# Transposed halves of the last two chunks: made twice on TensorE, or kept in HBM between their two uses

**Profiler page.** The page is one execution under the profiler, slowest core; times in us unless marked ns, Lnnn a source line. Parts: engine busy times, 40 slices in busy tenths (PEclk is TensorE's granted clock), DMA queues, the critical chain, the costliest instruction groups (busy, mean ns, idle before and its releaser), DMA issues.

```text
span 731.1 us, 12315 instructions
## 1 busy us (share of the span) xinstructions
PE 707.3 (97%) x4407; PEld 446.3 (61%) x4407; DVE 420.1 (57%) x772; ACT 436.4 (60%) x594; POOL 168.6 (23%) x173
## 2 busy tenths in 40 slices
PE   8999979999999999999999999999999999999994
PEld 7677733333333333333378788887777777778883
DVE  2899873464646465464666534673333333444896
ACT  3554479999999999999945553111222222332256
POOL 0526020211000000000006651144233233206740
PEclk9999989999999999999999999999999999999998
DMA  8144958665767586574349116019955555425663
GB/s 313 64 152 153 203 165 239 110 114 97 125 103 122 84 135 97 105 111 91 99 90 360 57 58 216 1 35 369 356 162 172 164 159 167 145 87 150 195 217 145
DMA packets 56493, 109.47 MB, mean 150 GB/s; under 512 B 11568, under 2 KB 21424, under 8 KB 56432
## 3 DMA queue, kind: packets, MB, share of 16 engines
q1 hardware_dynamic: 40736, 70.89, 40.1%
q0 software_dynamic: 7216, 23.86, 10.9%
q10 hardware_dynamic: 8480, 13.91, 5.1%
HBM read 72.19 MB, written 31.98 MB: 142 GB/s over the span
## 4 chain that ended last, share of the span: by engine, by line
PE 78%; ACT 8%; issue 5%; DVE 5%; DMA 3%; POOL 1%; ACTq 0%; DVEq 0%; POOLq 0%
PE out_ps L932 14%; PE ring L915 12%; PE bank L1780 11%; PE bank L1651 9%; PE acc L481 9%; ACT prob L800 6%; PE bank L1790 6%; PE bank L1611 5%; PE bank L1696 4%; PE bank L1761 3%; DMA w<-in_w_qkv 2%; DVE rows L1546 1%; PE bank L1634 1%; DVE stats L1375 1%; DMA x_g<-x_scratch,table 1%
## 5 line engine op out<-in xcount | busy, mean ns | idle before, releaser
L800 ACT ACTIVATE prob<-ring 128x1024 f32<-128x1024 f32 (+1 forms) x320 | 266.2, 1031 | 3.1 <-PE ring L915 3.1
L932 PE MATMUL out_ps<-prob,v_st 128*32 128x512 f32 (+3 forms) x1536 | 157.8, 498 | 0.3 <-DVE prob L891 0.3
L915 PEld LDWEIGHTS ring<-q_st,k_st 64*128 64x128 f32 x768 | 66.9, 187 | 131.2 <-ACT prob L800 88.8
L891 DVE TENSOR_TENSOR prob<-prob,cap 128x256 f32<-128x256 f32 (+1 forms) x192 | 96.8, 518 | 70.7 <-ACT prob L800 68.8
L915 PE MATMUL ring<-q_st,k_st 64*128 64x512 f32 (+3 forms) x768 | 131.8, 412 | 3.4 <-POOL k_st L419 1.6
L1780 PE MATMUL bank<-w_all,x_t 128*128 x376 | 91.6, 386 | 0.0
L1321 ACT ACTIVATE gate<-bank 128x128 f32<-128x128 f32 x47 | 13.0, 277 | 101.4 <-PE bank L1780 101.4
L1780 PEld LDWEIGHTS bank<-w_all,x_t 128*128 128x128 f32 x376 | 67.7, 190 | 9.0
L1167 POOL DMA_INDIRECT x_g<-x_scratch,table x47 | 44.6, 948 | 96.3 <-PE bank L1761 94.6
L1524 DVE TENSOR_TENSOR acts<-bank,gate 128x128 f32<-128x128 f32 x47 | 13.7, 291 | 77.5 <-ACT gate L1321 77.5
L932 PEld LDWEIGHTS out_ps<-prob,v_st 128*32 128x32 f32 x1536 | 33.5, 108 | 39.6 <-issue 27.5
(11 more groups left out here) (235 smaller groups left out, 1135.0 us busy)
## 6 DMA issues: line engine op xcount, KB each, us to landing
y_scratch<-y ACTq DMA_DIRECT2D x47, 256.0 KB, 2.5
q_scratch<-parts SPq DMA_DIRECT2D x32, 256.0 KB, 3.4
q_st<-q_scratch SPq DMA_DIRECT2D x32, 256.0 KB
w_all<-in_w_gate_up SPq DMA_DIRECT2D x16, 512.0 KB, 8.7
k_st<-k_scratch SPq DMA_DIRECT2D x96, 64.0 KB
q_st<-q_scratch SPq DMA_DIRECT2D x32, 128.0 KB
rows<-in_x SPq DMA_DIRECT2D x4, 1024.0 KB, 10.7
o_c<-o_t SPq DMA_DIRECT2D x64, 64.0 KB, 3.8
```

Of the source, the lines that this page charges most:

```text
L800: nc.scalar.activation(prob_view(kt, j, a, b), score_view(ring[n % 3], kt, half, j), ACT.Exp, scale=SCALE).then_inc(expd, 1)
L891: nc.vector.tensor_tensor(diag, diag, cap[:].unsqueeze(1).to_broadcast([P, heads, P]), ALU.min).then_inc(masked, 1)
L915: last = nc.tensor.matmul(view[:, 2 * z + jj if j is None else z, :], k_st[parity][rows, kt * P:(kt + 1) * P], q_st[parity][rows, jj, a:b] ...
L932: last = nc.tensor.matmul(out_ps[VW * h:VW * (h + 1), a:b], v_st[g % 2][:, kt, :], prob_of(kt)[:, h, a - first_of(kt):b - first_of(kt)], s ...
```

**Starting point.**

| | before |
|---|---|
| median of 3 runs | 732.39 us |
| lowest, highest | 731.98, 734.89 us |
| the profiled execution's own time | 733.25 us |
| its span | 731.1 us |
| mean granted clock of TensorE | 0.989 |
| PE (TensorE) busy | 707.3 us, 97% of the span |
| ACT (ScalarE) busy | 436.4 us, 60% |
| DVE (VectorE) busy | 420.1 us, 57% |
| POOL (GpSimd) busy | 168.6 us, 23% |
| DMA | 109.47 MB, mean 150 GB/s |
| chain that ended last | PE 78%, ACT 8%, issue 5%, DVE 5%, DMA 3% |

**Computes.**

```python
def _moe_forward(x, gate_w, w_gate_up, w_down, shared_w_gate_up, shared_w_down):
    x2 = x.reshape(-1, orig_shape[-1])
    gu_s = x2 @ shared_w_gate_up.T
    g_s, u_s = jnp.split(gu_s, 2, axis=-1)
    shared_out = jax.nn.silu(g_s) * u_s @ shared_w_down.T
    ...
    gu = jnp.einsum('th,eih->eti', x2, w_gate_up)
    g, u = jnp.split(gu, 2, axis=-1)
    act = jax.nn.silu(g) * u
    out_e = jnp.einsum('eti,ehi->eth', act, w_down)
    moe_out = jnp.einsum('eth,te->th', out_e, combine)
    return (moe_out + shared_out).reshape(orig_shape)
...
x = _layernorm(x + _L0_attn_ref(x, ...), axis=-1)
x = _layernorm(x + _L0_ffn_ref(x, ...), axis=-1)
```

**Modification.**

`turn_late` and the two copies of its result go. Once chunk 2 (then 3) is split, the SyncE queue stores its high and its low half into a scratch in HBM, 1 MB each, four in all; the load of the first wave of experts waits until they have landed. Four loads of 1 MB bring the halves back into `late_hi` and `late_lo`, each issued when slot tiles 37, 39, 41 and 43 have gone through the down product; the shared expert of the last chunks waits for all four. The rest of the diff hands the scratch tensor through.

```diff
--- before.py
+++ after.py
@@ -964,7 +964,7 @@
     return dict(sync=sync, scalar=scalar, gpsimd=gpsimd, vector=vector, tensor=tensor), ended, first, first_loaded, load_x, spread_inverse, stage_sums
 
 
-def transform(nc, ins, out, x_s, y_s, ident, small, place, a_hi, a_lo, wo_hi, wo_lo, w_gate, fold, eps, rows, o_c, d_c, d_x, staged,
+def transform(nc, ins, out, x_s, y_s, l_s, ident, small, place, a_hi, a_lo, wo_hi, wo_lo, w_gate, fold, eps, rows, o_c, d_c, d_x, staged,
               inverted, inverse_in, x_in, attention, ended, load_x, spread_inverse, stage_sums):
 
 
@@ -974,7 +974,6 @@
         DEPTH = 4
         LAST_PAIR = BATCH * KC - 1
         HALF_CHUNKS = CHUNKS // 2
-        LATE_TURNS = HALF_CHUNKS * TILES
 
         stats, moments, spread, scale, offset, slots, weights, table, owner = small
 
@@ -1036,7 +1035,7 @@
         count_ps = bank[6][:, T * EXPERTS:(T + 1) * EXPERTS]
         table_ps = bank[6][:, (T + 1) * EXPERTS:(T + 1) * EXPERTS + 2 * SLOT_TILES]
         sums_ps = bank[2:6]
-        x_ps, gu_ps, act_ps, late_ps, y_ps = bank[6:8], bank[0:2], bank[2], bank[3], bank[4:6]
+        x_ps, gu_ps, act_ps, y_ps = bank[6:8], bank[0:2], bank[2], bank[4:6]
 
         sw_in = [sem(f"sw_in{p}") for p in range(SHARED)]
         sw_high, sw_split, divided = sem("sw_high"), sem("sw_split"), sem("divided_last")
@@ -1056,17 +1055,17 @@
         gathered, stored = [sem(f"gathered{j}") for j in range(DEPTH)], [sem(f"stored{j}") for j in range(DEPTH)]
         x_turned, x_kept, e_gated, e_silued, e_acted, act_turned, act_kept, e_downed, y_kept = [
             sem(n) for n in ("x_turned", "x_kept", "e_gated", "e_silued", "e_acted", "act_turned", "act_kept", "e_downed", "y_kept")]
-        late_turned, late_high, late_low = sem("late_turned"), sem("late_high"), sem("late_low")
+        late_out, late_in = sem("late_out"), sem("late_in")
         returned = [sem(f"returned{t}") for t in range(T)]
         weighted, normed_last, finished = sem("weighted"), sem("normed_last"), sem("finished")
         block = c.enter_context(nc.Block())
 
 
 
-        LATE_FROM = 38
+        LATE_FROM = 37
 
         FIRST_ROWS = 7
-        assert SLOT_TILES - LATE_FROM > LATE_TURNS
+        assert SLOT_TILES > LATE_FROM + 2 * (2 * HALF_CHUNKS - 1)
 
         def halves_of(n):
             return (t_hi[n], t_lo[n]) if n < HALF_CHUNKS else (late_hi[n - HALF_CHUNKS], late_lo[n - HALF_CHUNKS])
@@ -1097,8 +1096,14 @@
                 sp.wait_ge(normed, (n + 1) * TILES)
                 sp.dma_start(x_s[n * CHUNK:(n + 1) * CHUNK, :].rearrange("(t p) d -> p t d", p=P),
                              rows[:, n * TILES:(n + 1) * TILES, :]).then_inc(rows_out, DMA)
+            for n in range(HALF_CHUNKS, CHUNKS):
+
+                sp.wait_ge(turned_low, (n + 1) * TILES)
+                for part, src in enumerate((t_hi[n], t_lo[n])):
+                    sp.dma_start(l_s[n - HALF_CHUNKS, part].rearrange("p (k t) -> p k t", k=KC), src.bitcast(F32)).then_inc(late_out, DMA)
 
             sp.wait_ge(logit_made, CHUNKS)
+            sp.wait_ge(late_out, 2 * HALF_CHUNKS * DMA)
             load_experts(0)
 
             sp.wait_ge(routed, 1)
@@ -1106,6 +1111,12 @@
 
             sp.wait_ge(upped, HALF_CHUNKS * SHARED)
             load_experts(2)
+            for j in range(2 * HALF_CHUNKS):
+                n, part = divmod(j, 2)
+
+                sp.wait_ge(e_downed, LATE_FROM + 2 * j)
+                sp.dma_start((late_hi, late_lo)[part][n][:].bitcast(F32), l_s[n, part].rearrange("p (k t) -> p k t", k=KC)
+                             ).then_inc(late_in, DMA)
             for t in range(T):
 
                 sp.wait_ge(*((normed, T + t + 1) if t < T - 1 else (normed_last, 1)))
@@ -1307,13 +1318,6 @@
                 if tile >= 2:
                     act.wait_ge(e_gated, tile - 1)
                 nc.scalar.activation(x_t[b][:], x_ps[b][:].rearrange("p (k t) -> p k t", k=KC), ACT.Copy).then_inc(x_kept, 1)
-
-                if LATE_FROM < tile <= LATE_FROM + LATE_TURNS:
-                    n, t = divmod(tile - LATE_FROM - 1, TILES)
-
-                    act.wait_ge(late_turned, tile - LATE_FROM)
-                    nc.scalar.activation(late_hi[n][:, :, t * P:(t + 1) * P], late_ps[:].rearrange("p (k t) -> p k t", k=KC),
-                                         ACT.Copy).then_inc(late_high, 1)
 
                 act.wait_ge(e_gated, tile + 1)
                 if tile >= 2:
@@ -1527,13 +1531,6 @@
 
                 dve.wait_ge(act_turned, tile + 1)
                 nc.vector.tensor_copy(acts_t[b][:], act_ps[:, b * P:(b + 1) * P]).then_inc(act_kept, 1)
-                if LATE_FROM <= tile < LATE_FROM + LATE_TURNS:
-                    n, t = divmod(tile - LATE_FROM, TILES)
-                    cols = slice(t * P, (t + 1) * P)
-
-                    dve.wait_ge(late_high, tile - LATE_FROM + 1)
-                    tt(late_lo[n][:, :, cols], late_ps[:].rearrange("p (k t) -> p k t", k=KC), late_hi[n][:, :, cols], ALU.subtract
-                       ).then_inc(late_low, 1)
             keep_result(SLOT_TILES - 1)
 
             def weigh_in(t):
@@ -1659,7 +1656,7 @@
                 if u == 0:
                     pe.wait_ge(added, T - 1)
                 elif u == HALF_CHUNKS * SHARED:
-                    pe.wait_ge(late_low, LATE_TURNS)
+                    pe.wait_ge(late_in, 2 * HALF_CHUNKS * DMA)
                     pe.wait_ge(e_acted, SLOT_TILES - 1)
                 else:
                     pe.wait_ge(silued, u)
@@ -1793,15 +1790,6 @@
             def owner_of(tile):
                 return pe.value_load(owner[0:1, tile:tile + 1], min_val=0, max_val=EXPERTS - 1)
 
-            def turn_late(i):
-                t = HALF_CHUNKS * TILES + i
-                if i >= 1:
-
-                    pe.wait_ge(late_low, i)
-                for k in range(KC):
-                    last = nc.tensor.transpose(late_ps[:, k * P:(k + 1) * P], rows[:, t, k * P:(k + 1) * P], ident[:])
-                last.then_inc(late_turned, 1)
-
             turn_gathered(0)
             turn_gathered(1)
             make_down(7)
@@ -1822,8 +1810,6 @@
                     pe.wait_ge(ew_in[wave], (WAVES[wave + 1] - tile) * 2 * DMA)
                 gate_and_up(tile, e)
                 down(tile - 1, last_e)
-                if LATE_FROM <= tile < LATE_FROM + LATE_TURNS:
-                    turn_late(tile - LATE_FROM)
                 last_e = e
 
             u = HALF_CHUNKS * SHARED
@@ -1845,6 +1831,7 @@
         m_s = dram("m_scratch", HEADS, 2, TOKENS)
         r_s = dram("r_scratch", BATCH * KC, 2 * REP, SEQ)
         x_s, y_s = dram("x_scratch", TOKENS, DIM), dram("y_scratch", SLOT_TILES * P, DIM)
+        l_s = dram("late_scratch", CHUNKS // 2, 2, P, KC * CHUNK)
         sb = lambda n, s, d=F32: c.enter_context(nc.sbuf_tensor(n, s, d))
         ident = sb("ident", [P, P])
         bound, loose = sb("bound", [P, 1]), sb("loose", [1, 1], I32)
@@ -1912,7 +1899,7 @@
             attention["tensor"](pe, projected["products"])
 
         attention_and_before = dict(sync=sync, scalar=scalar, gpsimd=gpsimd, vector=vector, tensor=tensor)
-        transform(nc, ins, out, x_s, y_s, ident, small, place, a_hi, a_lo, wo_hi, wo_lo, w_gate, fold, eps, rows, o_c, d_c, d_x, staged,
+        transform(nc, ins, out, x_s, y_s, l_s, ident, small, place, a_hi, a_lo, wo_hi, wo_lo, w_gate, fold, eps, rows, o_c, d_c, d_x, staged,
                   inverted, inverse_in, x_in, attention_and_before, ended, load_x, spread_inverse, stage_sums)
```

**After the run.** Change in run time: -0.41%.

The changed kernel takes 729.72 us (median of 20 executions, 729.02 to 732.94) against 732.82 us before (20 executions, 731.95 to 735.21). The ratio is 0.9959, with a 95% interval of 0.9949 to 0.9969: faster by 0.41%, or 3.0 us, between 2.3 and 3.7.

A forecast was written before the change was run, and what follows sets the result against it. TensorE was taken as the bound through the last slot tiles into the shared expert's first gate product; eight transposes less give 732.4 - 2.9 = 729.5 us, with stores and loads free. Range 728.3 to 732.6 us; within 0.5%: 0.80.

The forecast's parts named there:

- 2.9 us less TensorE time: Last slot tiles of the loop: without a late transpose each takes 3.21 us instead of 3.57, 0.36 us saved eight times.
- The copies on ScalarE and VectorE: Copies of the eight late transposes: their engines idle more than half of the loop, so removing them counts for nothing.
- The tail behind the loop: TensorE and then VectorE work after the loop: starts earlier by the same 2.9 us.
- The stores: 4 MB behind the split, ending near 452 us: first expert weights land some 12 us later, wanted only near 500, no cost.
- The loads: Last ten slot tiles: gathers keep up; last load, issued 9.6 us ahead of use, lands in 5 to 8 us, just in time.
- The risk that was named: Last load lands after 13.8 us, TensorE waits 4.2 us: 733.7 us; slower by over 0.5% was given 0.05.

**Why the prediction was right.**

The forecast was 729.5 us, no change beyond half a per cent, by 2.9 us less TensorE time. Measured are 729.72 us and a ratio of 0.9959, 0.9949 to 0.9969.

**The cause.** The gain is the TensorE time of the eight late transposes (`turn_late`). With the transposes alone put back into the changed kernel, without their copies, the kernel took 732.82 us, 1.000 of before. With the transposes alone taken from the kernel before it took 730.11 us, 0.9967. The traces say the same: from its first to its last weight load for a gate and up product the loop took 151.2 us before, 148.5 us in the changed kernel, 151.1 us with the transposes put back and 148.6 us with only the transposes taken out. The copies on ScalarE and VectorE cost nothing that could be measured: even with them, from 620 to 640 us, ScalarE was busy 7.23 of 20 us and VectorE 9.39 of 20 us in the kernel before.

**The size.** The prediction took the difference of two slot tiles, 3.57 with a late transpose and 3.21 without, and not the 8 x 4 x 273 ns = 8.7 us that the matmul durations add up to, nor the chain's 0.44 us each. That step decides the size: the durations of matmuls that follow each other overlap. A late transpose cost 0.37 us and not the chain's 0.44, since the gate and up product behind a late transpose took 1.73 us, and 1.79 us without one. A likely reading, which no run tests, is that the transpose had hidden part of a weight load: with it the product's first weight load began 0.11 us ahead of its first matmul (626.63 and 626.74 us), without it 0.03 us (623.07 and 623.10 us). The traces have 0.37 us for each of the middle six and 0.43 us for the first. The prediction counted eight alike and missed that the eighth gave nothing. The last slot tile has no gathered rows to transpose ahead of it, so its product now waits for ScalarE's copy of its rows, which ends at 647.81 us, and runs 1.99 us instead of 1.79. From the product before it to its own end the loop took 4.93 us with the eighth transpose and takes 5.00 us without. The loop gave 2.58 us in the two profiled executions instead of 2.9, well inside the spread of executions. The tail behind the loop came earlier as a whole, as predicted: 77.0 us from the shared expert's gate to the end in both.

**The stores.** The prediction had them end near 452 us and the first expert weights 12 us late, in a stretch where DMA is idle until 490 us. It was right that they cost nothing and wrong by how much they delay. The stores of chunk 2 started at 427.8 us, those of chunk 3 at 434.7, while the queue had to wait for the logits until 441.3 us anyway; the first weights were issued at 442.6, 1.3 us later (2.0 us later counted from the store ahead of them). The error is that all 4 MB were set behind the moment at which the first weights used to be issued, where both pairs of stores started before it, on an idle queue.

**The loads.** The estimate was 5 to 8 us to land, with 9.6 us given. They landed 7.5 to 7.9 us after their issue, at the long end of the estimate, the last one after 7.6 us, 1.4 us ahead of its use. They shared the DMA engines at a share of 0.90 where it was 0.57 without them, and TensorE was busy 20.00 of 20 us with and without. With stores, loads and their waits taken out altogether the kernel took 730.24 us, a ratio of 0.9958 (0.9945 to 0.9971) against 0.9959, and its loop 148.6 us against 148.5: no cost of the trip through HBM is seen. The Trainium skill, "DMA: Bandwidth & Descriptors", section "Bandwidth", has 6.15 us for 1 MB into SBUF, for a transfer issued from GpSimd and the span without setup. These loads, issued from the SyncE queue beside other traffic, took 1.4 to 1.8 us more, counted from issue to landing, and it is their measured time that decided.

**The risk that was named.** The other side was a load that lands too late, at 733.7 us. With the loads issued two slot tiles later the kernel took 733.44 us (1.0006, interval 0.9993 to 1.0019), so the gain does hang on that slack. That this is so close to 733.7 us is in part luck: the forecast was made of a landing of 13.8 us and a wait of 4.2 us at full clock, while in the two traced executions the load landed after 8.0 and 7.8 us, TensorE's matmuls waited 4.9 and 4.7 us, and a low clock behind the wait took 2.1 and 2.2 us more, for 737.39 and 736.16 us. With the loads four slot tiles earlier it took 729.41 us (0.9952, 0.9931 to 0.9973), no different from the changed kernel within the interval: the slack of 1.4 us was enough.

**What to carry to other kernels.**

Price work on a saturated engine by the cadence of the loop with and without it, read from starts, and not by durations of pipelined matmuls: here 0.37 us against 4 x 273 ns = 1.09 us. Where TensorE is the bound, a result that is needed twice can be kept in HBM in place of being made again: here 8 MB of DMA traffic bought 3 us. It hangs on when the loads are issued: three slot tiles ahead of the use they cost nothing that was seen, one slot tile ahead the whole gain was gone (733.44 us). The first and the last iteration of a loop are to be looked at by themselves, since removed work may have been what hid another engine there: here the first step gave 0.43 us, the middle ones 0.37 us and the last nothing.

**What was not expected of the hardware.**

A wait of TensorE costs more than its length. In the kernel with its loads issued two slot tiles later, two executions were traced. In both TensorE's matmuls waited for the last load, 4.9 and 4.7 us (its weight loads 5.7 and 5.5 us), and behind the wait the granted clock was 0.50, that is 1.2 GHz, so that the first twelve products took 4.88 and 4.99 us instead of 2.75. So a wait of 4.9 us cost 7.0 us, and one of 4.7 us 6.9 us. In both traces the clock fell within the wait, behind a loop in which TensorE had been busy all the time. The nine other executions of that kernel took 731.3 to 735.7 us, less than such a wait with the low clock behind it makes (729.7 + 7.0 = 736.7 us); the fastest lie even below what the wait alone would make (734.6 us). Why is open.
